# Twenty-two more unread matmuls in the first fifty microseconds of an attention and expert layer on eight cores

## The edit

Four more unread products stand ahead of the merge and one more behind it. In 17 of the first 29 slots, one more follows the score and its partner.

```diff
-WAKE_FIRST, WAKE_NEXT, WAKE_THEN = 11, 2, 3
+WAKE_FIRST, WAKE_NEXT, WAKE_THEN = 15, 3, 3
+WARM_SLOTS = (7, 8, 9, 11, 13, 14, 15, 16, 17, 18, 19, 20, 21, 25, 26, 27, 28)
...
                 if 0 <= slot < SHIFT_LAG:
                     partner(slot)
+                if slot in WARM_SLOTS:
+                    wake(1)
                 if slot == ALL_UNITS:
                     pe.wait_ge(max_taken, ALL_UNITS)
```

## What the kernel has to compute

```python
x = L0_attn_x                      # 16 x 512 x 128
xn = _layernorm(x, axis=-1)
x = x + _L0_attn_ref(xn, Wqkv, Wout) + _L0_ffn_ref(xn, Wq, Wk_c, Wv_c, Wk, Wv, Wo, ...)

# in the first: 16 heads of 8
scores = jnp.einsum('bhqd,bhkd->bhqk', q, k) * scale
attn = _stable_softmax(scores)     # exp(x - max) / (sum + eps)
out = jnp.einsum('bhqk,bhkd->bhqd', attn, v)

# in the second
q = (src @ Wq).reshape(Bb, Tt, H, DH).transpose(0, 2, 1, 3)
k = (src @ Wk_c @ Wk).reshape(Bb, Tt, H, DH).transpose(0, 2, 1, 3)
v = (src @ Wv_c @ Wv).reshape(Bb, Tt, H, DH).transpose(0, 2, 1, 3)
```

## The kernel as it stood

| what | before |
| --- | --- |
| time, median of three runs | 279.42 us |
| the profiled execution's own time | 279.25 us |
| its span on the slowest core (core 5) | 277.2 us |
| spans of the eight cores | 275.8 to 277.2 us |
| busy, core 5: PE, DVE, ACT, POOL | 259.0, 237.9, 191.9, 114.0 us |
| core 5, the 11 products ahead of the merge | 4.45 us, from 1.25 us on |
| core 5, granted clock from 8 to 10 and from 10 to 12 us | 0.64 and 0.51 |
| core 0, the same two stretches | 1.00 and 1.00 |
| core 0, wait of the merge for the factors' transfer | 0.67 us, to 6.79 us |
| core 5, DVE busy from 32 to 44 us | 11.87 us |

### Its profile

One profiled execution on the slowest core, in us unless ns is written; L12 is line 12 of the kernel. 1 busy time (PEld: TensorE's weight loads), 2 busy tenths in 40 slices (PEclk: granted clock), 3 DMA queues, 4 the chain that ended last, 5 costly groups with the idle time before them and its releaser, 6 DMA issues.

```text
span 277.2 us, 5113 instructions; the slowest of 8 cores (275.8 to 277.2 us)
## 1 busy us (share of the span) xinstructions
PE 259.0 (93%) x1724; PEld 88.1 (32%) x1724; DVE 237.9 (86%) x393; ACT 191.9 (69%) x401; POOL 114.0 (41%) x241
## 2 busy tenths in 40 slices
PE   8788878999999999999999999999888999999993
PEld 3342222323333433433343322332124242222212
DVE  1678999999999898788898899899999998884773
ACT  1163147999898788977866578689674567659961
POOL 8739651131001134326560348174867232154510
PEclk9799999999999999999999999999999999999999
DMA  6136607435534424440043100000000000001001
GB/s 160 60 82 167 152 3 189 104 67 132 141 104 116 119 83 94 138 173 0 23 96 90 34 0 2 4 2 1 0 5 0 2 2 1 3 2 40 0 2 38
DMA packets 13154, 16.84 MB, mean 61 GB/s; under 512 B 2332, under 2 KB 9308, under 8 KB 12988
## 3 DMA queue, kind: packets, MB, share of 16 engines
q1 hardware_dynamic: 13128, 16.52, 23.5%
HBM read 9.40 MB, written 6.82 MB: 58 GB/s over the span
## 4 chain that ended last, share of the span: by engine, by line
PE 58%; DVE 21%; POOL 10%; issue 5%; ACT 4%; POOLq 0%; DVEq 0%; ACTq 0%
PE o_ps L706 17%; PE score_ps L674 14%; PE side_ps L816 10%; DVE negmax L1050 10%; PE shift_ps L688 4%; DVE weights L1107 4%; PE side_ps L743 3%; PE side_ps L723 3%; POOL hidden L1357 2%; ACT weights L886 2%; PE side_ps L772 1%; PE score_ps L838 1%; DVE roped L1172 1%; POOL vt L1286 1%; PE side_ps L756 1%
## 5 line engine op out<-in xcount | busy, mean ns | idle before, releaser
L1050 DVE TENSOR_REDUCE negmax<-score_ps 128x1 f32<-128x512 f32 x256 | 161.0, 681 | 13.7 <-PE score_ps L674 12.6
L886 ACT ACTIVATE weights<-shift_ps 128x512 f32<-128x512 f32 x223 | 125.8, 599 | 45.0 <-PE shift_ps L688 44.1
L674 PE MATMUL score_ps<-kt,qt 64*128 64x512 bf16 x256 | 85.3, 383 | 7.3 <-DVE negmax L1050 5.2
L688 PE MATMUL shift_ps<-qt,kt 64*128 64x512 bf16 x223 | 76.7, 384 | 0.0
L706 PE MATMUL o_ps<-weights,vt 128*32 128x256 f32 (+1 forms) x768 | 72.5, 461 | 1.8 <-DVE weights L1107 1.0
L674 PEld LDWEIGHTS score_ps<-kt,qt 64*128 64x128 bf16 x256 | 19.5, 93 | 89.5 <-DVE negmax L1050 64.1
L1107 DVE TENSOR_SCALAR weights<-weights 128x2048 f32<-128x2048 f32 x31 | 39.9, 1291 | 4.2 <-ACT weights L886 4.2
L706 PEld LDWEIGHTS o_ps<-weights,vt 128*32 128x32 f32 x768 | 16.4, 108 | 29.3 <-issue 16.7
L1369 POOL TENSOR_TENSOR roped<-roped 128x256 f32<-128x256 f32 (+1 forms) x16 | 14.0, 873 | 27.7 <-ACT roped L974 27.1
L1315 POOL CAST max_parts<-negmax 128x16 bf16<-128x16 f32 x16 | 4.7, 297 | 46.5 <-DVE negmax L1050 46.5
L688 PEld LDWEIGHTS shift_ps<-qt,kt 64*128 64x128 bf16 x223 | 17.9, 93 | 4.6 <-ACT weights L886 3.7
(11 more groups left out here) (154 smaller groups left out, 292.5 us busy)
## 6 DMA issues: line engine op xcount, KB each, us to landing
kt<-k_dram SPq DMA_DIRECT2D x30, 96.0 KB, 2.8
qt<-q_dram SPq DMA_DIRECT2D x30, 96.0 KB, 3.1
k_dram<-k_parts SPq DMA_DIRECT2D x8, 192.0 KB, 2.9
q_dram<-q_parts SPq DMA_DIRECT2D x8, 192.0 KB, 3.4
w_ffn_sb<-in_w_ffn_dram SPq DMA_DIRECT2D x1, 1152.0 KB, 6.8
k_dram<-k_parts SPq DMA_DIRECT2D x8, 128.0 KB, 2.4
q_dram<-q_parts SPq DMA_DIRECT2D x8, 128.0 KB, 3.1
x_in<-in_x_dram SPq DMA_DIRECT2D x2, 256.0 KB, 4.8
```

The source lines that it names most:

```text
L674: pe.matmul(score_ps[:, u % SCORE_BANKS, :], qt[p % 2][row:row + ROWS, i // 2, 128 * tile:128 * tile + 128], kt[p % 2][row:row + ROWS, i / ...
L688: pe.matmul(to, kt[p % 2][row:row + ROWS, i // 2, 128 * tile:128 * tile + 128], qt[p % 2][row:row + ROWS, i // 2, :], start=True, stop=Tru ...
L886: act.activation(weights[:, QUAD * (quad % 2) + j, tile, :], shift_bank(u), ACT.Exp, scale=SCALE).then_inc(weighed, 1)
L1050: dve.tensor_reduce(negmax[:, n % 2, tile, i % 2, i // 2:i // 2 + 1], score_ps[:, u % SCORE_BANKS, :], AX.X, ALU.max, negate=True).then_in ...
```

## Forecast, written ahead of the run

The slowest core, set by granted clock, bounds the kernel; no added product lies on the path. With both larger clock losses gone it ends at 276.4 us, 0.8 us sooner, giving 278.6 us, range 277.8 to 279.5 us.

## On the chip

Change in run time: +0.29%.

The change makes the kernel slower by 0.29%: the median is 280.62 us in 20 runs, against 279.75 us for the kernel before in 20 runs beside it; the ratio is 1.0029, with a 95% interval of 1.0016 to 1.0043. The ratio and all counts of cores leave out the executions in the chip's slower state, here two, of 284.11 and 312.17 us. The profiled execution took 279.93 us, with a span of 277.9 us on core 0.

What follows compares the result with a forecast made beforehand.

Steps and rivals of the forecast that it cites:

- Each costs about 0.21 us.: Added unread products on TensorE: 0.21 us each, from two behind the merge taking 0.61 us, about 0.4 us of it issue.
- VectorE's maxima leave 0.21 us per slot.: In the slots VectorE's maxima set the pace, TensorE waits 0.21 us each, so 17 products adding 3.6 us are nearly free.
- The way to a slower end: Products at slot 16's value projection and side jobs delay scores; VectorE stalls 0.2 us in two or three places; 279.9 us; slower 0.07.
- The merge: Ahead of the first transpose, five products add 1.1 us inside core 5's 1.43 us gap; the transpose starts no later.
- the early loss: A core's clock drop in the first 50 us; core 5's, at the first transpose, should go, 1.4 us.
- The clock: Cores that lose the 2.4 GHz level end later, each loss costing 1.2 to 1.4 us; the slowest core sets the end.
- The loss at the transpose: Core 5's clock drops after waiting 1.43 us ahead of the first transpose; closing the gap should remove it, 1.4 us.
- The loss behind 43 us: Core 1's clock drop behind slots with 0.21 us waits; its going was less certain; if it stays, only 0.2 us sooner.
- The loss at the tail: Core 7's smaller clock loss, behind 50 us, was called out of the change's reach.

## Looking back

### Why the prediction was wrong

**Main cause.** The 17 products in the slots each took TensorE 0.42 us, not the 0.21 us that was counted, since they use all 128 rows between scores that use 64. A slot became 0.64 us long, over VectorE's 0.60 us for a maximum, and VectorE waited. An undisturbed core went from 275.8 to 276.9 us, 1.1 us more. With each of these products split into two of half the rows (one of them into another unread bank) and the rest of the change kept, the fastest cores ended at 275.7 and 275.8 us and the kernel took 278.68 us against 279.40 for the kernel before.

**"Each costs about 0.21 us."** This is the step that failed. The price came from the products around the merge, where one product of all rows follows another; for the two behind the merge it is right, though the 0.4 us taken off as issue are the way to the last result. Between half-row products the distance is 0.32 us on either side. The Trainium skill, "TensorEngine Tiling (Array Packing)", section "Key Properties", says that changing the tiling mode, not just the tile, drains TensorE. The trace agrees in kind: 0.32 us where the mode changes and 0.22 us where it doesn't. The records don't separate a drain from the 0.10 us weight load that starts with each such product.

**"VectorE's maxima leave 0.21 us per slot."** The room was in fact larger: a maximum takes 0.60 us and a score with its partner 0.22 us, which leaves 0.38 us; the 0.21 us was read off a wait, which is what remains when the 0.39 us to a matmul's last result is counted as busy. But the product took 0.42 us, and more than the room was filled. The room also served to catch up behind side jobs, where scores came every 0.22 us before.

**The way to a slower end.** The prediction named the mechanism, late scores behind side jobs, but gave it 0.2 us in two or three places. It was 0.40 and 0.35 us in two places and 0.35 us in small waits among 17 maxima. That a slot could become longer than a maximum was not seen. Nor was a second delay: on two of the eight profiled cores TensorE waited another 0.77 and 0.52 us at 73 us for the transfer of the row maxima. In the profiles that wait appears only with full-row products in the slots; how they bring it about is open.

**The merge.** The prediction had the five products fit into the wait ahead of the transpose, which would start no later. This held on half of the cores only. With these five alone the fastest cores still ended at 275.8 us, but on four of the eight the transpose started 0.2 to 0.4 us late (with the whole change 0.2 to 0.5 us), and of 45 cores that lost no clock 25 ended at 276.0 us or later, against 17 of 64 before. Ahead of the merge the price of 0.21 us failed too: the first products of an execution start 0.43 us apart, and on these cores most of the 15 did, so that they took 6.22 us on one core and 4.77 us on another. On the early loss the five products did help: cores that surely had one fell from 77 of 184 to 15 of 96.

**The clock.** The loss at the transpose went as forecast: it shows on none of the 24 profiled cores with the five products, on two of eight before and on five of eight with the products in the slots alone. The loss behind 43 us was called uncertain, and it went too where both parts were in: for sure 2 of 144 cores had an early loss with the whole change, against 15 of 96 with the five products alone. The loss at the tail was left as it was; the prediction put it out of reach. With half-row products the profiled execution still had two cores at 0.991 and 0.992, both dropping behind 270 us. The gain was real. The slowest core had a median of 277.3 us before and 276.7 us with half-row products, 0.6 us won where up to 0.8 was forecast. The full-row products gave back 1.1 us on every core, and 1.8 us on the slowest, whose median was 278.5 us, and the sum is a loss.

**What follows for the range.** 277.8 to 279.5 us held the half-row kernel, at 278.68, and not the one that was built, at 280.62.

### What to carry to other kernels

A filler product is priced by its neighbours: take the distance of starts in the same mix of row counts, not from a stretch of equal products. When it goes into the slack of a pipelined loop, add the slot up and hold it against the pace of the engine that sets the time; at 0.64 against 0.60 us the loop also loses its power to catch up. When the slowest of several cores counts, removing a clock loss that any of them may have pays only when the others of its size go too and no core pays for it: count them over many executions, core by core.

### What the runs showed of the hardware

- A product of all 128 rows between pairs of 64 rows starts 0.32 us behind the pair, and the next pair 0.32 us behind it, at the upper clock level; pair behind pair takes 0.22 us. What of the 0.10 us is a drain and what an exposed weight load was not tried.
- Whether a core drops its clock in a given place changes from execution to execution with the same program: of 184 cores of the kernel before, at least 77 dropped early, and at least 71, at 0.997 or more, did not. The length of the last wait doesn't tell which: in the profiled execution of the kernel before, core 5 dropped behind 1.43 us and core 6 behind 0.49 us (and 0.89 us at the merge), while core 3, with 1.51 us at the same place, kept its level.
- Unread products of half the rows, in pairs, kept the clock as well as those of all rows: 0 of 96 cores dropped early for sure, against 2 of 144.
- The first products of an execution, 128 rows and 512 columns each, start 0.43 us apart and later ones 0.22 us, although the profile lists a granted clock of 1.00 from the start. Where the distance falls differs by core: 11 of them took 4.10 to 4.88 us and 15 took 4.69 to 6.37 us.
